# Terrace matmuls issued before the score strip instead of after it in each chunk of an attention head

**Trace summary.** How to read it: one execution, slowest core, us unless ns; L and a number is a source line. 1 busy time by engine, 2 the same in 40 slices (tenths; PEclk the granted TensorE clock), 3 DMA queues, 4 the chain that set the end, 5 groups by cost and what they waited for, 6 DMA issues and landing times.

```text
span 9151.3 us, 57865 instructions; the slowest of 8 cores (9130.3 to 9151.3 us)
## 1 busy us (share of the span) xinstructions
PE 3935.2 (43%) x15363; PEld 1331.2 (15%) x15363; DVE 2591.2 (28%) x6167; ACT 1075.4 (12%) x2860; POOL 24.5 (0%) x43
## 2 busy tenths in 40 slices
PE   0053433445433434665533433433533434356664
PEld 0021111111111111222211111111211111122221
DVE  0223333432433432101022333433333434310101
ACT  0002112110111110000000111111011111100000
POOL 0000000000000000000000000000000000000000
PEclk9985555556555556787866555555655555589897
DMA  8300000000000001122221000000000000021122
GB/s 173 98 19 1 0 1 0 1 14 0 0 0 0 1 0 28 29 41 42 49 78 35 0 1 0 1 0 0 14 1 0 1 0 0 14 40 38 33 40 84
DMA packets 416895, 201.02 MB, mean 22 GB/s; under 512 B 381764, under 2 KB 381764, under 8 KB 416582
## 3 DMA queue, kind: packets, MB, share of 16 engines
q10 hardware_dynamic: 378880, 92.35, 5.6%
q0 software_dynamic: 15984, 44.04, 2.5%
q1 hardware_dynamic: 21718, 60.94, 1.9%
HBM read 88.19 MB, written 44.05 MB: 14 GB/s over the span
## 4 chain that ended last, share of the span: by engine, by line
PE 31%; DVE 28%; DMA 12%; issue 12%; ACT 10%; ACTq 4%; DVEq 2%; SPq 0%; POOLq 0%
PE ps_strip L95 19%; DVE pool_a L95 16%; ACT pool_a L95 10%; DMA pool_q<-scr_wd 6%; PE ps_a L95 5%; DVE pool_q L95 5%; ACTq L95 4%; DVE C_sb L95 3%; PE ps_t L95 3%; PE ps_b L95 3%; DVEq L95 2%; PE ps_c L95 1%; DMA pool_q<-x 1%; DMA pool_a<-x 1%; DVE y_fm L95 1%
## 5 line engine op out<-in xcount | busy, mean ns | idle before, releaser
L95 PE MATMUL ps_strip<-pool_q 64*128 64x64 bf16 (+5 forms) x3040 | 815.0, 404 | 1396.9 <-DVE pool_a L95 1126.6
L95 PE MATMUL ps_strip<-xn,pool_a 128*128 128x512 bf16 x4096 | 1077.2, 429 | 723.4 <-DMA pool_a<-scr_wu 386.0
L95 ACT ACTIVATE pool_a<-ps_strip 128x128 bf16<-128x128 f32 (+9 forms) x1600 | 790.0, 494 | 2124.4 <-PE ps_c L95 1939.5
L95 PE MATMUL ps_strip<-pool_a 128*64 128x512 bf16 x1280 | 774.9, 605 | 467.2 <-DVE pool_a L95 464.8
L95 DVE TENSOR_TENSOR pool_a<-pool_a,pool_q 128x512 bf16<-128x512 bf16 x1280 | 886.6, 693 | 160.9 <-DVE pool_a L95 10.3
L95 DVE CAST pool_q<-ps_strip 128x512 bf16<-128x512 f32 (+1 forms) x224 | 206.1, 920 | 1809.2 <-PE ps_strip L95 1799.3
L95 PE MATMUL ps_a<-pool_a,C_sb 128*32 128x512 bf16 (+3 forms) x512 | 279.1, 545 | 993.9 <-DVE C_sb L95 993.9
L95 DVE TENSOR_TENSOR pool_a<-pool_a,tri_sb 128x128 bf16<-128x128 bf16 x512 | 115.5, 226 | 1876.3 <-ACT pool_a L95 1876.3
L95 PEld LDWEIGHTS ps_strip<-xn,pool_a 128*128 128x128 bf16 x4096 | 433.1, 108 | 1366.0 <-issue 1042.1
L95 PEld LDWEIGHTS ps_strip<-pool_q 64*128 64x128 bf16 (+1 forms) x3040 | 238.0, 112 | 1737.0 <-issue 1693.4
L95 PE MATMUL ps_t<-id_sb,pool_a 128*64 128x128 bf16 (+2 forms) x1280 | 138.6, 256 | 685.2 <-DVE pool_a L95 558.9
(11 more groups left out here) (110 smaller groups left out, 2643.4 us busy)
## 6 DMA issues: line engine op xcount, KB each, us to landing
out<-pool_q SPq DMA_DIRECT2D x32, 512.0 KB
pool_a<-x SPq DMA_DIRECT2D x16, 512.0 KB
pool_a<-x POOLq DMA_DIRECT2D x16, 512.0 KB, 3.8
pool_q<-x SPq DMA_DIRECT2D x16, 512.0 KB
pool_q<-x POOLq DMA_DIRECT2D x16, 512.0 KB, 4.8
pool_q<-wg POOLq DMA_DIRECT2D x1, 6144.0 KB, 44.7
scr_wg<-pool_q SPq DMA_DIRECT2D x1, 6144.0 KB
pool_q<-wu POOLq DMA_DIRECT2D x1, 6144.0 KB, 41.9
```

The costliest lines, as they stand in the source:

```text
L95: inst = getattr(raw, op.name)(*op.args, **op.kw)
```

**Timings so far.**

| what | value |
|---|---|
| time, median of 2 runs | 9159.4 us (9142.22 to 9176.58) |
| time of the profiled execution | 9153.05 us |
| span of the profiled execution, slowest core (core 7) | 9151.3 us |
| spans of the 8 cores | 9130.3 to 9151.3 us |
| granted TensorE clock, mean of core 7 | 0.630 |
| busy: TensorE matmul, VectorE, ScalarE | 43%, 28%, 12% |
| idle of ScalarE before the strip's exponentials, released by `ps_c` | 1939.5 us |
| terrace matmuls on `ps_c` | 1024, median 262 ns |

**Task.**

```python
xn = _layernorm(x)
q, k, v = xn @ Wq.T, xn @ Wk.T, xn @ Wv.T            # 16 heads of 64
scores = einsum('bnhd,bmhd->bhnm', q, k) / sqrt(64)  # causal
# terrace: softmax over the own and the previous segment of 64 tokens
att_t = softmax(where(causal & (dblk == 0 or dblk == 1), scores, -inf))
out_t = einsum('bhnm,bmhd->bhnd', att_t, v)
# full softmax, weighted by row and summed over the rows of each segment
att = softmax(scores)
pcs = (att.reshape(b, H, 32, 64, L) * exp(index_decays)).sum(axis=-2)
w = decayed running sum of pcs over segments, normalised
kv = einsum('bhrs,bshd,bshe->brhde', w, k, v)
out_lin = q @ kv
y = tw * out_t + (1 - tw) * out_lin
s = y @ Wc.T
out = x + s * silu(ffn(xn))
```

**Modification.** The block that computes the strip of scores, with its two waits, moves from before the terrace matmuls to behind them, within the same chunk. ScalarE's wait, which follows, is for all that TensorE was given until then; the last of it was the second terrace matmul and is now the last matmul of the strip. Nothing is added or removed.

```diff
         for c in range(NCH):
             s4 = c % 4
             w = 128 * c + 128
-            pe.wait(ac)
-            pe.wait(dv)
-            last = None
-            for t in range((w + 511) // 512):
-                n = min(512, w - 512 * t)
-                last = self.pe_mm(rb, self.ps_strip[:, 512 * t : 512 * t + n],
-                                  qh(c * 128, 128), kh(512 * t, n),
-                                  start=True, stop=True)
-            pe.inc(last)
             if c % 4 == 0 and c >= 4:
                 pe.wait(dv)
             slot = self.ps_c[:, s4 * 65 : s4 * 65 + 65]
...
                              va[:, c, i, :], start=True, stop=True,
                              tile_position=(0, 64))
             pe.inc(mm1)
+            pe.wait(ac)
+            pe.wait(dv)
+            last = None
+            for t in range((w + 511) // 512):
+                n = min(512, w - 512 * t)
+                last = self.pe_mm(rb, self.ps_strip[:, 512 * t : 512 * t + n],
+                                  qh(c * 128, 128), kh(512 * t, n),
+                                  start=True, stop=True)
+            pe.inc(last)
 
             ac.wait(pe)
             e0 = s4 * 2048
```

**Predicted.** The chunk loop was taken as a closed ring of TensorE, ScalarE and VectorE, each link paid in full. Even heads 36 us plus odd heads 81 us make 117 us, from 9159 to 9042 us, range 9012 to 9085.

**Outcome.** Run time went down by 1.1%.

The changed kernel takes 9063.3 us (median of 11 runs, 9027.1 to 9158.6), the kernel before 9159.8 us (median of 10 runs). The ratio is 0.989 with a 95% interval of 0.986 to 0.992. That is 99 us less, with an interval of 72 to 125 us. In the five longest of these executions (9068.7 us and more) the cores of one die had a granted clock of 0.605 to 0.625 while those of the other die took 8994 to 9032 us; ratios leave out an execution in which the dies lie over 1% apart, as in the longest here (9158.6 us), and medians keep it. The profiled execution has both dies at 0.63.

What follows compares the result with a forecast made beforehand.

Steps and rivals of the forecast that it cites:

- The saving in a chunk: Chunk loop: ScalarE released by the scores instead of the terrace pair, saving 0.19 us in even heads, 0.42 us in odd.
- How many chunks: Saving holds in 12 of 16 chunks; in 0, 4, 8 and 12 the pair precedes the scores, no even-head gain.
- The small terms of odd heads: Odd heads, chunks 0, 4, 8, 12: about 0.1 us gained by one drain fewer, the same lost at column-sum matmuls.
- The other side: ScalarE released by the strip's last column, or moved pair delaying the next strip's weight load: about 9155 us; no separate chance.

**Why the prediction was right.**

**The main cause.** In the kernel before, ScalarE's exponentials waited for everything that TensorE had been given, and the last of it was a pair of small terrace matmuls that the exponentials do not read. TensorE, ScalarE and VectorE take turns in this loop (one strip buffer), so the pair's time was paid in each of 512 chunks. The change puts the pair ahead of the strip in TensorE's order; in 12 of 16 chunks it then runs beside the exponentials of the chunk before, and the time fell by 99 us (72 to 125). That this release is the cause, and not the order, is shown by the kernel in which the old order was kept and only ScalarE's wait was set to the strip's last matmul: it took 9005.8 us against 9169.2 us before, 166 us less, more than the change itself gave.

**The saving in a chunk.** The prediction took 0.19 us for a chunk of an even head, the pair's end beyond the strip's, and 0.42 us for one of an odd head, where TensorE also waits for its own last matmul at the change of base partition (a drain, below). The trace after shows 0.20 and 0.42 us, read from the strip's start to ScalarE's start, and over the heads of all cores the time from one chunk's mask to the next fell by 0.20 us and by 0.41 to 0.42 us (medians). With the new order in odd heads alone, odd heads kept their 4.9 us and even heads lost none, so each kind gave its own share.

**How many chunks.** It counted 12 of 16 chunks a head, as in chunks 0, 4, 8 and 12 the pair still waits for VectorE and stands ahead of the strip on the path. From mask to mask, chunks 4, 8 and 12 became 0.02 us longer in even heads and 0.00 to 0.05 us longer in odd ones. Chunk 0 became 0.12 us shorter in even heads, which the prediction had put at nothing. With each pair issued four times the heads of the changed kernel grew by 1.6 to 1.7 us, which is the price of these four chunks (1.14 + 3 x 0.16); in the old order they grew by 3.6 us (1.14 + 15 x 0.16). With ScalarE released by the strip in all 16 chunks, heads lost 3.4 and 6.8 us instead of 2.5 and 4.9.

**The small terms of odd heads.** It expected 0.1 us back in chunks 0, 4, 8 and 12, and the same lost at the column sums. In chunk 4 of head 1 both are there: from `ps_c`'s copy-out to ScalarE it was 1.94 us (873.00 to 874.94) and is 1.83 us (865.35 to 867.18). The first column-sum matmul started 0.37 us after the start of the VectorE operation that releases it (867.47 to 867.84) and now starts 0.47 us after it, with the drain between. The lines of the timelines, before and then after:

```profile
867.47 0.22 DVE L95 SCALAR_TENSOR_TENSOR C_sb<-rcp,eido,inv_bc 128x1 bf16<-128x1 f32 x1
867.84 0.58 PE L95 MATMUL ps_a<-pool_a,C_sb 128*32 128x512 bf16 x1 [3.92 <-DVE C_sb L95]
...
873.00 0.43 DVE L95 CAST pool_a<-ps_c 128x260 bf16<-128x260 f32 x1 [0.58 <-PE ps_a L95]
...
874.94 0.54 ACT L95 ACTIVATE pool_a<-ps_strip 128x448 bf16<-128x448 f32 x1 [9.56 <-PE ps_c L95]
```

```profile
859.70 0.22 DVE L95 SCALAR_TENSOR_TENSOR C_sb<-rcp,eido,inv_bc 128x1 bf16<-128x1 f32 x1
860.17 0.59 PE L95 MATMUL ps_a<-pool_a,C_sb 128*32 128x512 bf16 x1 [4.02 <-DVE C_sb L95]
...
865.35 0.43 DVE L95 CAST pool_a<-ps_c 128x260 bf16<-128x260 f32 x1 [0.59 <-PE ps_a L95]
...
867.18 0.54 ACT L95 ACTIVATE pool_a<-ps_strip 128x448 bf16<-128x448 f32 x1 [9.57 <-PE ps_strip L95]
```

Chunk 0 of odd heads got nothing back (its mask comes 0.00 us earlier after the head's start, median), while the last column sums of a head cost 0.10 us with nothing against it. So these terms did not cancel as forecast: with the 0.05 us of chunk 4 an odd head lost 0.15 us by them.

**The sum.** 117 us were forecast, 36 in even heads and 81 in odd ones, to 9042 us. The heads of the traces give 16 x (2.5 + 4.9) = 118 us. Added up chunk by chunk they are 39 us in even heads (0.20 us instead of 0.19, and the 0.12 us of chunk 0) and 78 us in odd ones (the small terms). Both shares are 3 us off, in opposite directions; that the sum fits to a microsecond is luck in that part. The spans of the two dies give 108 and 134 us. The timed ratio gives 99 us (72 to 125) and a median of 9063 us, inside the range of 9012 to 9085. The 118 us lie inside the interval of the timed difference. Each kernel has a trace of one execution alone, in which the heads agree within 0.2 us on all cores; what lies between 118 and 99 us in the others is not shown.

**The other side.** The way in which nothing would change was that ScalarE is held by the strip anyway, or that the pair delays the next strip. In the old order, three more pairs delayed ScalarE by their whole 0.16 us; in the new order the next strip started 2.06 us after the exponential behind four pairs, against 2.05 us behind one (the kernel with ScalarE released by the strip).

**What to carry to other kernels.**

A wait for "all that an engine has been given" also waits for work that the waiting engine doesn't read. In a ring of engines with one buffer, look at what stands last in front of each release, and wait for the number of the last instruction that is needed; here this gave 166 us (149 to 182) where moving the instructions gave 99 (72 to 125). The price of such a link is read as the distance from the end of what is needed to the end of what is waited for, drains between them included, times the number of turns; the busy times don't show it. Here they stayed the same within 1 us for ScalarE's exponentials and VectorE's mask, while the waits before them shrank by 119 and 125 us.

**What the runs showed of the hardware.**

With each pair issued four times, the six further matmuls of 65 columns on the two column halves of the array took 0.16 us together, 0.027 us each, whereas eight in a row on one tile place (64 columns) took 0.58 us, about 0.046 us each after the first 0.26. The two halves of a pair overlap: in the second chunk of the first head on core 0, in both kernels with four pairs, the two matmuls of a pair start 2 to 6 ns apart, and one pair 54 to 74 ns after the other. This agrees with the Trainium skill, "TensorEngine Tiling (Array Packing)", Key Properties, by which different tiles can execute in parallel.

In the first chunk of a head, one matmul of the pair has 64 rows (shape 64*64) and the other 128 rows (128*64), and eight of them in turn took 1.56 us against 0.42 for two: 0.19 us each, seven times as much. In the first head on core 0 the starts of these eight lie 0.16 to 0.19 us apart. The same section of the Trainium skill says that changing the tiling mode, and not just the tile, drains TensorE; the trace agrees: pairs of one shape start 0.05 to 0.07 us apart, matmuls of alternating shapes 0.16 us or more. In this kernel the price is paid once a head (0.42 us for the pair instead of 0.27). That it could be avoided by giving both matmuls 128 rows wasn't tried.
